# Another order of the steps on the six queues of a deformable-convolution kernel

**Profile.** One profiled execution on the slowest core, in us unless ns is written; L12 is line 12 of the kernel. 1 busy time (PEld: TensorE's weight loads), 2 busy tenths in 40 slices (PEclk: granted clock), 3 DMA queues, 4 the chain that ended last, 5 costly groups with the idle time before them and its releaser, 6 DMA issues.

```text
span 2744.2 us, 67646 instructions
## 1 busy us (share of the span) xinstructions
PE 2131.3 (78%) x21747; PEld 1327.1 (48%) x21747; DVE 2183.3 (80%) x2775; ACT 1635.8 (60%) x3541; POOL 1651.7 (60%) x2752
## 2 busy tenths in 40 slices
PE   6955569764647887888888888888888888888886
PEld 2411124211125565565666566566555656655664
DVE  8777867696978888888788887888878788888882
ACT  3565745585626665666666566666556666656662
POOL 6947570093937566566656566666656566665663
PEclk9978779887868999999999999999999999999999
DMA  6700028201006668777667877766777776678775
GB/s 244 270 0 24 21 98 296 106 1 42 0 1 151 162 175 176 178 189 189 168 163 179 177 181 187 188 165 173 174 170 175 179 194 168 175 173 176 183 193 150
DMA packets 310281, 412.71 MB, mean 150 GB/s; under 512 B 29508, under 2 KB 244040, under 8 KB 297928
## 3 DMA queue, kind: packets, MB, share of 16 engines
q1 hardware_dynamic: 236488, 378.33, 48.6%
q10 hardware_dynamic: 73728, 33.59, 9.9%
HBM read 267.88 MB, written 76.81 MB: 126 GB/s over the span
## 4 chain that ended last, share of the span: by engine, by line
issue 18%; POOL 18%; DVE 14%; DMA 11%; PE 8%; SPq 4%; POOLq 1%; DVEq 1%; ACT 1%; ACTq 0%
DVE strip L1314 7%; DMA V<-values 6%; DMA out<-ob 4%; POOL T L556 4%; SPq L428 3%; DVE T L1335 3%; POOL T L552 3%; POOL T L554 2%; PE strip L912 2%; PE strip L944 2%; POOL Wb L573 2%; POOL xn L580 1%; POOL Wb L570 1%; POOL Wb L571 1%; DVE xn L1293 1%
## 5 line engine op out<-in xcount | busy, mean ns | idle before, releaser
L944 PE MATMUL strip<-A,V 120*32 120x64 f32 x16384 | 528.1, 299 | 166.6 <-DMA V<-values 101.3
L1314 DVE SCALAR_TENSOR_TENSOR strip<-z,dw,strip 128x512 f32<-128x512 f32 x768 | 578.8, 754 | 61.7 <-PE strip L912 42.2
L944 PEld LDWEIGHTS strip<-A,V 120*32 120x32 f32 x16384 | 474.5, 133 | 206.5 <-issue 167.0
L1335 DVE TENSOR_TENSOR T<-hat 128x648 f32<-128x648 f32 x512 | 508.0, 1032 | 28.7 <-POOL Wb L573 27.5
L552 POOL TENSOR_TENSOR T<-T 128x144 f32<-128x144 f32 x256 | 157.7, 616 | 614.0 <-DVE T L1335 614.0
L736 ACT ACTIVATE hat<-omb 128x288 f32<-128x288 f32 x256 | 104.7, 409 | 530.0 <-PE omb L904 507.6
L955 PE MATMUL strip<-O,op 128*128 128x512 f32 x512 | 271.5, 656 | 95.3 <-DVE ob L1350 95.2
L505 POOL TENSOR_TENSOR WT<-V,A 128x512 f32<-128x512 f32 x128 | 162.6, 1272 | 283.6 <-DVE V L1148 283.6
L912 PE MATMUL strip<-z,dwd 128*128 128x512 f32 x512 | 256.8, 625 | 32.6 <-DVE dwb L1317 19.6
L773 ACT ACTIVATE z<-z,zab 128x128 f32<-128x128 f32 x576 | 234.4, 482 | 64.3 <-DMA z<-in_xz 49.0
L904 PE MATMUL omb<-om_t,dwb 128*128 128x216 f32 x1024 | 272.1, 391 | 0.0
(11 more groups left out here) (191 smaller groups left out, 4082.4 us busy)
## 6 DMA issues: line engine op xcount, KB each, us to landing
V<-values SPq DMA_DIRECT2D x256, 480.0 KB
A<-in_xb SPq DMA_DIRECT2D x64, 1024.0 KB, 4.9
z<-in_xz SPq DMA_DIRECT2D x32, 1152.0 KB, 9.0
xn<-in_xp SPq DMA_DIRECT2D x32, 1024.0 KB, 6.7
values<-vrow SPq DMA_DIRECT2D x128, 256.0 KB
A<-WT SPq DMA_DIRECT2D x512, 64.0 KB, 7.0
A<-WT ACTq DMA_DIRECT2D x512, 64.0 KB, 6.7
out<-ob SPq DMA_DIRECT2D x128, 256.0 KB, 6.5
```

The source lines that it names most:

```text
L944: mm = nc.tensor.matmul(av_ps[32 * j:32 * j + 32, s % SG, n * 64:(n + 1) * 64], V[0:IN, v0 + 32 * j:v0 + 32 * j + 32], A_p[0:IN, :, :, j, ...
L1314: own.did_as(nc.vector.scalar_tensor_tensor(out=acc, in0=src, scalar=dw[:, k:k + 1], in1=acc, op0=ALU.mult, op1=ALU.add), "depthwise")
L1335: ins = nc.vector.tensor_tensor(dst, y, x, ALU.mult)
```

**Old kernel.**

| what | value |
|---|---|
| median of three runs | 2751.0 us |
| the profiled execution's own time | 2746.03 us |
| its span | 2744.2 us |
| PE busy | 2131.3 us, 78% |
| DVE busy | 2183.3 us, 80% |
| ACT busy | 1635.8 us, 60% |
| POOL busy | 1651.7 us, 60% |
| mean granted TensorE clock | 0.902 |
| HBM read, written | 267.88 MB, 76.81 MB |

**Reference program.**

```python
# x: (4, 128, 128, 128) float32, NCHW; _gn is a group norm of 32 groups
x = x + _L0_conv_ref(_gn(x), ...)       # two axial passes of a small state-space model
x = x + _L1_conv_ref(_gn(x), ...)       # deformable convolution, 8 groups of 16 channels, 3x3 taps
...
def _L1_conv_ref(x, dw_w, dw_b, om_w, om_b, vp_w, vp_b, op_w, op_b):
    v = (xh @ vp_w.T + vp_b).reshape(n, h, w, c)                      # values
    dw = depthwise_3x3(x, dw_w) + dw_b
    om = (dw_as_tokens @ om_w.T + om_b)                               # offsets and masks
    out = _dcn_core(v, offset, mask)      # bilinear samples of v at 9 taps plus offset, times mask, summed
    out = out.reshape(n, L, c) @ op_w.T + op_b
    return jnp.transpose(out.reshape(n, h, w, c), (0, 3, 1, 2))
```

**Change tried.** The lists ORDER of SyncE, GpSimd, ScalarE, TensorE and VectorE, and three of the constants that say by how many bands a list runs ahead, are replaced. Every list holds the same steps as before; only their order and the band that each belongs to within one turn of the loop differ. The functions that do the work are unchanged.

```diff
--- before.py
+++ after.py
@@ -82,9 +82,9 @@
 AROW = G * NPB + 16
 NV = 4
 DVE_AHEAD = 3
-PE_AHEAD = 3
-ACT_AHEAD = 3
-POOL_AHEAD = 0
+PE_AHEAD = 2
+ACT_AHEAD = 2
+POOL_AHEAD = 1
 SP_AHEAD = 4
 VROW = IC * NP * C
 VSLOT = NP * C
@@ -434,10 +434,10 @@
                 sp.dma_start(strip, ob[:, s % 2, :]).then_inc(out_dma[s % 2], 16)
 
 
-            ORDER = [(write_values, 0, 2), (load_values, 7, 1), (write_values, 1, 2), (load_values, 0, 2), (load_values, 1, 2),
-                     (store, 3, 0), (store, 0, 1), (load_weights, 0, 2), (store, 1, 1), (load_weights, 1, 2), (write_values, 2, 2),
-                     (load_values, 2, 2), (write_values, 3, 2), (load_values, 3, 2), (load, 0, 3), (load_turned, 0, 4), (load_values, 4, 2),
-                     (store, 2, 1), (load_values, 5, 2), (load_values, 6, 2)]
+            ORDER = [(write_values, 3, 1), (load_values, 4, 1), (store, 3, 0), (load_values, 5, 1), (write_values, 0, 2),
+                     (load_values, 6, 1), (load_values, 7, 1), (store, 0, 1), (write_values, 1, 2), (load_values, 0, 2), (store, 1, 1),
+                     (load_values, 1, 2), (load_weights, 0, 2), (load_weights, 1, 2), (write_values, 2, 2), (load_values, 2, 2),
+                     (store, 2, 1), (load_values, 3, 2), (load, 0, 3), (load_turned, 0, 4)]
 
             def band(t):
                 starts = [band_start(t + ahead) for ahead in range(SP_AHEAD + 1)]
@@ -581,8 +581,8 @@
 
             PER = NCH * (3 + 5)
 
-            ORDER = [(window, 0, 0), (window, 1, 0), (window, 2, 0), (window, 3, 0), (shift, 0, 0), (window, 4, 0), (shift, 1, 0),
-                     (window, 5, 0), (window, 6, 0), (window, 7, 0), (shift, 2, 0), (shift, 3, 0)]
+            ORDER = [(shift, 1, 0), (window, 5, 0), (window, 6, 0), (window, 7, 0), (shift, 2, 0), (window, 0, 1), (shift, 3, 0),
+                     (window, 1, 1), (window, 2, 1), (window, 3, 1), (shift, 0, 1), (window, 4, 1)]
 
             def band(t, own):
                 for step, i, ahead in ORDER:
@@ -794,11 +794,11 @@
 
             act.wait_ge(tab_ready, 1)
 
-            ORDER = [(weights_t, 6, 1), (evict, 6, 0), (evict, 7, 0), (weights_t, 7, 1), (load_lower, 0, 1), (load_lower, 1, 1),
-                     (load_lower, 2, 1), (load_lower, 3, 1), (hats, 2, 2), (residual, 0, 1), (evict, 0, 1), (evict, 1, 1), (hats, 3, 2),
-                     (weights_t, 0, 2), (hats, 4, 2), (evict, 2, 1), (weights_t, 1, 2), (hats, 5, 2), (turned, 0, 3), (evict, 3, 1),
-                     (weights_t, 2, 2), (hats, 6, 2), (turned, 1, 3), (evict, 4, 1), (turned, 2, 3), (weights_t, 3, 2), (hats, 7, 2),
-                     (turned, 3, 3), (weights_t, 4, 2), (hats, 0, 3), (weights_t, 5, 2), (evict, 5, 1), (hats, 1, 3)]
+            ORDER = [(weights_t, 7, 0), (load_lower, 0, 0), (load_lower, 1, 0), (load_lower, 2, 0), (load_lower, 3, 0), (hats, 2, 1),
+                     (residual, 0, 0), (evict, 0, 0), (evict, 1, 0), (hats, 3, 1), (weights_t, 0, 1), (hats, 4, 1), (weights_t, 1, 1),
+                     (evict, 2, 0), (hats, 5, 1), (weights_t, 2, 1), (hats, 6, 1), (evict, 3, 0), (turned, 0, 2), (weights_t, 3, 1),
+                     (turned, 1, 2), (turned, 2, 2), (hats, 7, 1), (weights_t, 4, 1), (turned, 3, 2), (weights_t, 5, 1), (evict, 4, 0),
+                     (hats, 0, 2), (evict, 5, 0), (hats, 1, 2), (evict, 6, 0), (weights_t, 6, 1), (evict, 7, 0)]
 
             def band(t):
                 for step, i, ahead in ORDER:
@@ -956,12 +956,12 @@
                 mm.then_inc(proj_ready, 1)
 
 
-            ORDER = [(apply, 5, 0), (offsets, 7, 1), (values, 1, 1), (project, 1, 0), (transposed, 4, 1), (taps, 1, 2), (offsets, 0, 2),
-                     (offsets, 1, 2), (transposed, 5, 1), (apply, 6, 0), (transposed, 6, 1), (apply, 7, 0), (transposed, 7, 1),
-                     (taps, 2, 2), (values, 2, 1), (project, 2, 0), (project, 3, 0), (offsets, 2, 2), (taps, 3, 2), (transposed, 0, 2),
-                     (values, 3, 1), (offsets, 3, 2), (offsets, 4, 2), (apply, 0, 1), (apply, 1, 1), (apply, 2, 1), (project, 0, 1),
-                     (transposed, 1, 2), (offsets, 5, 2), (apply, 3, 1), (transposed, 2, 2), (apply, 4, 1), (offsets, 6, 2), (values, 0, 2),
-                     (taps, 0, 3), (transposed, 3, 2)]
+            ORDER = [(values, 3, 0), (offsets, 3, 1), (taps, 3, 1), (offsets, 4, 1), (apply, 0, 0), (apply, 1, 0), (apply, 2, 0),
+                     (project, 0, 0), (transposed, 1, 1), (offsets, 5, 1), (transposed, 2, 1), (offsets, 6, 1), (apply, 3, 0),
+                     (offsets, 7, 1), (transposed, 3, 1), (values, 0, 1), (project, 1, 0), (taps, 0, 2), (transposed, 4, 1), (apply, 4, 0),
+                     (values, 1, 1), (apply, 5, 0), (transposed, 5, 1), (offsets, 0, 2), (offsets, 1, 2), (apply, 6, 0), (transposed, 6, 1),
+                     (apply, 7, 0), (transposed, 7, 1), (taps, 1, 2), (values, 2, 1), (project, 2, 0), (transposed, 0, 2), (taps, 2, 2),
+                     (offsets, 2, 2), (project, 3, 0)]
 
             def band(t):
                 for step, i, ahead in ORDER:
@@ -1352,12 +1352,12 @@
             dve.wait_ge(prep, 6)
             PER = NQ * (P9 - NTAP - 1)
 
-            ORDER = [(products, 6, 1), (scale, 2, 1), (masked, 7, 1), (bias, 1, 1), (products, 7, 1), (columns, 0, 3), (depthwise, 2, 2),
-                     (depthwise, 3, 2), (scale, 3, 1), (masked, 0, 2), (masked, 1, 2), (products, 0, 2), (final, 1, 0), (depthwise, 4, 2),
-                     (final, 2, 0), (depthwise, 5, 2), (bias, 2, 1), (final, 3, 0), (products, 1, 2), (masked, 2, 2), (bias, 3, 1),
-                     (depthwise, 6, 2), (products, 2, 2), (depthwise, 7, 2), (masked, 3, 2), (products, 3, 2), (masked, 4, 2),
-                     (scale, 0, 2), (products, 4, 2), (masked, 5, 2), (products, 5, 2), (scale, 1, 2), (final, 0, 1), (bias, 0, 2),
-                     (depthwise, 0, 3), (masked, 6, 2), (depthwise, 1, 3)]
+            ORDER = [(masked, 7, 1), (bias, 1, 1), (final, 1, 0), (products, 7, 1), (columns, 0, 3), (scale, 3, 1), (masked, 0, 2),
+                     (products, 0, 2), (masked, 1, 2), (products, 1, 2), (depthwise, 2, 2), (depthwise, 3, 2), (bias, 2, 1), (final, 2, 0),
+                     (depthwise, 4, 2), (depthwise, 5, 2), (final, 3, 0), (masked, 2, 2), (products, 2, 2), (depthwise, 6, 2),
+                     (depthwise, 7, 2), (bias, 3, 1), (masked, 3, 2), (products, 3, 2), (masked, 4, 2), (products, 4, 2), (scale, 0, 2),
+                     (final, 0, 1), (masked, 5, 2), (scale, 1, 2), (products, 5, 2), (bias, 0, 2), (masked, 6, 2), (scale, 2, 2),
+                     (products, 6, 2), (depthwise, 0, 3), (depthwise, 1, 3)]
 
             def band(t, own):
                 for step, i, ahead in ORDER:
```

**Effect.** The edit saved 0.91% of the run time.

The kernel after takes 2724.7 us (median of four runs, 2721.9 to 2725.7) against 2748.4 us for the kernel before measured beside it: a ratio of 0.9909, 95% interval 0.9887 to 0.9931. That is 23.7 us less, where 96 us had been forecast.

A forecast was written before the change was run, and what follows sets the result against it. A once-a-band chain of stores, projections, depthwise work and a load of V was taken to bound the kernel; 3.0 plus 1.5 us saved, less 1.5 us, over 32 bands gave 2751 - 96 = 2655 us, range 2580 to 2750 us.

The forecast's parts named there:

- A chain of stores, projections, depthwise work and a load of V closes on itself once a band: In the steady loop, this chain was said to set the length of a band, 58.8 us, with no engine full.
- the sum: VectorE's waits per band: 3.0 us and perhaps 1.5 us saved, about 1.5 us returned, leaving 3.0 us over 32 bands, 96 us.
- The store's wait goes nearly whole, 3.0 us a band: On VectorE, final 3's wait for store 1 to land, 3.0 us a band, should go nearly whole.
- Of the waits for hats and values 1.5 us a band go: On VectorE, perhaps 1.5 us a band should go from waits for hats (2.7 us) and values (1.6 us).
- About 1.5 us a band comes back, through loads 6 and 7 behind the next write of values: Loads 6 and 7 now stand behind the write of the next band's values, costing about 1.5 us a band.
- The strongest way to slower: Late loads 6 and 7 stall TensorE at their applies, a chain about 1.5 us longer: 2799 us; slower by over 0.5% 0.11.

**Why the direction was right and the size wrong.**

The main cause of the small gain, 23.7 us, is that the new lists open the chain that set the length of a band, and that GpSimd's windows take back most of what this frees. Leaving the first three additions of each window out on GpSimd puts numbers to both. The old order with them left out still takes 2748.1 us, as with whole windows: there VectorE's waits for the stores grow instead, from 70.4 to 100.7 us between 1200 and 2600 us of the trace, TensorE waits 69.4 us for the loads of V, and a lighter GpSimd changes nothing. The new order takes 2669.5 us with them left out and 2724.7 us with them. So with light windows the order is worth 2748.1 - 2669.5 = 78.6 us, and whole windows cost the new order 55.2 us of it and the old order nothing. (That 78.6 - 55.2 gives back the measured difference follows from these two facts and is no further proof.) The cut takes away work and contention at once, and how the 55 us divide between them is open. The weight loads lie on the same chain of the new order, and no run shortened them.

- *A chain of stores, projections, depthwise work and a load of V closes on itself once a band.* Right, with a small slip in its length: 58.8 us was read between two stores, and the mean of the bands from 1200 to 2600 us is 59.7 us, which changes no term of the sum by more than 0.1 us. After the change VectorE's wait for the stores (70.4 us in these 1400 us) and TensorE's for the loads of V (72.9 us) are gone from the trace, and the chain that ended last holds neither.
- *The store's wait goes nearly whole, 3.0 us a band.* Right: 70.4 us became none.
- *Of the waits for hats and values 1.5 us a band go.* Right in sum, wrong in its parts: the wait for values went whole (1.6 us a band), the one for hats stayed (2.7 and 2.6 us), although masked and products alternate now.
- *About 1.5 us a band comes back, through loads 6 and 7 behind the next write of values.* This is the step that failed, in place and in size. TensorE no longer waits for V at all. What came back is on VectorE and GpSimd: the wait for windows rose from 0.8 to 2.7 us a band, that for taps from 0.9 to 1.6, and the products took 18.0 instead of 15.8 us, together 4.8 us, less 0.9 us that `scale`, the multiplication of x ahead of the values, got shorter. The prediction had no term for the products' time, as if it were fixed. It depends on what GpSimd does at that moment. The new list puts products 3, 4, 5 and 6, and again 7, 0 and 1, close together. Computed from the two traces, 71 products instructions between 1200 and 2600 us now run for 95% or more of their time beside GpSimd's `shift` (its addition to x) and the first addition of a window, at 1853 ns each, where 23 did before, at 1815 ns; with no GpSimd work beside it one takes 827 ns. Counting what products instructions take above 827 ns, those that overlap `shift` for 30% of their time or more come to 32 us before and 73 us after, 41 of the 58 us by which the products' busy time grew. GpSimd's own list, which says where `shift` stands, was not changed in any run by itself, so whether a better place for it would win the time back is open.
- *The forecast as a whole.* 2655 us in a range of 2580 to 2750 us; the measured 2724.7 us lies in it, with a quarter of the expected 96 us. It multiplied by 32 bands, and the first bands of the new order gain nothing: its fifth `columns` instruction, one a band, starts 4.8 us later than before. The 96 us lie near the 78.6 us that the order is worth with light windows, but that does not bear the sum out: with light windows VectorE waits 138.1 us for hats in 1400 us, more than twice what it did, and the sum had this wait fall.
- *The strongest way to slower, a stall of TensorE at apply 6 and 7, whose loads of V come later in the new list.* It did not come: TensorE's wait for V went from 72.9 us to none.

No single move is the gain. With store 1 alone moved ahead of the weight loads, the old kernel took 2799.9 us, and SyncE stood 139.3 us in 1400 for the addition that feeds it. With that addition moved up as well it took 3012.1 us, and the addition waited up to 12.8 us for store 3 of the band before. Exchanging the whole list of one engine alone gave 3133.6 to 3472.0 us. Which of the moves are the least that are needed together was not found.

Nor did the two further moves that were tried on the new order win more. With products 1 and 6 set between the halves of a depthwise quarter VectorE's wait for windows fell from 63.9 us to none, but the wait for taps rose from 39.2 to 171.5 us and the kernel took 2778.7 us. With final 3 a step earlier the residual on ScalarE hardly waited (63.3 to 5.6 us), but final 3 then waited 18.7 us for its projection ahead of depthwise work, and the kernel took 2744.4 us.

**What to carry to other kernels.**

When several engines go through fixed lists, a wait that disappears is worth only the distance to the next closed chain; before the sum is made, each engine's busy time along the second longest chain has to be read too, also that of an engine that looks idle (GpSimd was 60% busy before, and afterwards its windows cost 55 us). Cutting the same work from both versions is a cheap way to find who holds each: no difference in one and 55 us in the other settled what seven moves of steps had not. In a kernel like this a list of one engine is no unit that can be tested alone: in these runs a step moved up in one list waited for its producer, or for the last reader of its buffer, in another.

**What the runs showed of the hardware.**

The time of an elementwise instruction on VectorE can depend on what GpSimd does beside it, and on its own operands. Grouped by how much of a products instruction's time a GpSimd instruction of the loop was under way (computed from the two traces, 1200 to 2600 us):

```
kernel   instruction                     GpSimd beside it   count   mean ns
before   products (2 inputs in SBUF)     under 5%           168     826
         products                        50 to 95%          67      1341
         products                        95% or more        93      1152
after    products                        under 5%           144     827
         products                        50 to 95%          164     1164
         products                        95% or more        74      1818
before   depthwise (1 input in SBUF,     under 5%           91      755
         accumulator in PSUM)            95% or more        159     754
```

The share of time is not all: in the kernel before, products with GpSimd busy throughout took 1152 ns in the mean, less than those with 50 to 95%. What GpSimd does counts too. Products beside `shift` and the first addition of a window took 1815 ns (23 of them), those beside the first two steps that write Wb 980 ns (31), and those inside the third addition 826 ns (15), no more than alone; there it was GpSimd's addition that took 1512 ns, where it takes 867 ns with no products beside it.

GpSimd is slowed as well. Three of its instructions in the kernel after, the first pair under a pair of products that took 2.94 us instead of about 1.6 us, the last one free of them:

```profile
1892.35 1.71 POOL L580 TENSOR_TENSOR xn<-xn,beta 128x512 f32<-128x512 f32 x1
1894.03 1.08 POOL L552 TENSOR_TENSOR T<-T 128x144 f32<-128x144 f32 x1
```

```profile
1865.88 0.49 POOL L552 TENSOR_TENSOR T<-T 128x144 f32<-128x144 f32 x1
```

The same addition takes 1.08 us beside the products and 0.49 us beside depthwise work. The Trainium skill, in "SBUF — State Buffer", section "Who interferes with whom", says that a VectorE instruction with two inputs in SBUF contends with a GpSimd instruction that reads SBUF, because its second input comes through an interface that both share. The trace agrees: products, with two inputs in SBUF, go from 827 to 1818 ns, and the depthwise instructions, which have one, stay at 754 and 755 ns.

The second thing is SyncE's issuing: the 16 loads of A in a row take 10.79 us of the queue's time in the kernel after, some 0.67 us each, in which no store and no load of V is issued:

```profile
1860.22 10.79 SPq L428 DMA_DIRECT2D A<-WT  x16
```

With the three additions of a window left out these loads take the largest shares of the chain that ended last, 21.1% for their way and 16.6% for their issuing, where the kernel after has 6.5% and 6.1%. No run tests whether they set the end there. The chain of that run from 1200 to 2600 us, by line:

```profile
by line: DMA A<-WT 21.1%; SPq L428 16.6%; PE strip L938 14.3%; issue 10.9%; DVE strip L1308 7.7%; DVE T L1329 7.7%; PE omb L898 3.2%; DVE hat L1318 2.7%; PE bank L917 2.3%; ACT WT L746 2.0%; ACT spare L734 1.8%; ACT hat L732 1.5%; DVE dwb L
```
